# Unread products, column groups of single places, and the copy of the sums in a graph layer

## The diff under test

A step's sums can be preceded by four products whose result nobody reads (19 steps in each of layers 1 to 3); 16 and 6 such products stand ahead of the last two tiles that are turned to columns before a layer. In a two-step take the places 0 to 9 go to the column groups 3, 3, 0, 1, 3, 3, 0, 1, 2, 3 in place of 3, 3, 3, 3, 3, 3, 0, 1, 2, 3. The copy of a finished set of sums moves from behind the first picks' ReLUs of the set's last step to between the two ReLUs of the next step.

```diff
-    def copies_at(l, j):
+    def copy_within(l, j):
 
-        return [s for s in range(NSET[l] - 1) if (1 if s == 0 else last_step(l, s)) == j] if l in MIXED else sets_at(l, j, COPY_BEHIND)
+        return next((s for s in range(NSET[l] - 1) if l in MIXED and last_step(l, s) + 1 == j), None)
...
     LATER_LANE = [(3, s == 0, False) for s in range(SW - G)] + [(0, True, True), (1, True, True), (2, True, True), (3, False, True)]
+    PAIR_LANE = [(3, True, False), (3, False, False), (0, True, False), (1, True, False), (3, False, False), (3, False, False),
+                 (0, False, True), (1, False, True), (2, True, True), (3, False, True)]
+
+    def lane_of(q, s):
+        return (LANE if q < 1 else PAIR_LANE if TAKE_STEPS[q] == 2 else LATER_LANE)[s]
...
                     if step_at(l, j) is not None:
-                        relu(l, step_at(l, j))
+                        relu(l, step_at(l, j), 0)
+                        if copy_within(l, step_at(l, j)) is not None:
+                            parts_copy(l, copy_within(l, step_at(l, j)))
+                        relu(l, step_at(l, j), 1)
                     if l not in MIXED:
-                        for s in copies_at(l, j):
+                        for s in sets_at(l, j, COPY_BEHIND):
                             parts_copy(l, s)
                     beside(l, j)
                     early_copy(l, early_of(l, j - 1))
                     if l in MIXED:
                         first, later = tiles_of(l, j)
                         pick_relus(l, first)
-                        for s in copies_at(l, j):
-                            parts_copy(l, s)
...
             def place_rows(l, T):
 
                 q, s = divmod(T, SW)
-                g, start, stop = (LANE if q < 1 else LATER_LANE)[s]
+                g, start, stop = lane_of(q, s)
...
+            def unread_products(l, j):
+
+                for s in range(NSET[l] - 1):
+                    if last_step(l, s) + FLUSH_BEHIND < j <= last_step(l, s + 1) + FOLD_BEHIND:
+                        pe.wait_ge(flushed, l * (NC + 1) + 4 + ORDER[l]["j", chunks_of(l, s)[-1]])
+                        for i in range(UNREAD):
+                            mm(ps[2][:, 0:P], ident[:, :], ident[:, :], True, True)
+
+            UNREAD = 4
...
                     for T in first:
                         take_rows(l, T)
+                    if l in MIXED:
+                        unread_products(l, j)
                     if step_at(l, j) is not None:
                         group_sums(l, step_at(l, j), places)
...
                 for t in range(NT):
                     r = row_tile(l, t)[1]
 
+
+                    for i in range({8: 16, 9: 6}.get(t, 0)):
+                        mm(ps[0][:, 0:P], ident[:, :], ident[:, :], True, True)
                     pe.wait_ge(row_cut, l * NT + max(t + 1, 8))
```

## The computation

```python
def _gine_layer(x, src, dst, edge_attr, eps, We, be, W1, b1, gamma, beta, W2, b2):
    e = edge_attr @ We + be
    m = jax.nn.relu(x[src] + e)
    agg = jax.ops.segment_sum(m, dst, num_segments=x.shape[0])
    h = ((1.0 + eps) * x + agg) @ W1 + b1
    mu = jnp.mean(h, axis=0)
    var = jnp.mean(jnp.square(h - mu), axis=0)
    h = (h - mu) * jax.lax.rsqrt(var + BN_EPS) * gamma + beta
    h = jax.nn.relu(h)
    return jax.nn.relu(h @ W2 + b2)
```

## Where the time went without the edit

| | before |
|---|---|
| median of 3 runs | 1631.5 us |
| profiled execution, its own time | 1633.64 us |
| span of its profile | 1631.9 us |
| mean granted TensorE clock | 0.958 |
| PE busy | 1454.7 us (89%), 7080 instructions |
| DVE busy | 1174.3 us (72%) |
| ACT busy | 965.6 us (59%) |
| POOL busy | 998.2 us (61%) |
| PE waited for ACT's ReLU of a ring slot | 94.8 us, 108 times |

### One profiled run, no edit

One profiled execution on the slowest core, in us unless ns is written; L12 is line 12 of the kernel. 1 busy time (PEld: TensorE's weight loads), 2 busy tenths in 40 slices (PEclk: granted clock), 3 DMA queues, 4 the chain that ended last, 5 costly groups with the idle time before them and its releaser, 6 DMA issues.

```text
span 1631.9 us, 22242 instructions
## 1 busy us (share of the span) xinstructions
PE 1454.7 (89%) x7080; PEld 637.3 (39%) x7080; DVE 1174.3 (72%) x2385; ACT 965.6 (59%) x1265; POOL 998.2 (61%) x1037
## 2 busy tenths in 40 slices
PE   2686988878999988999999999999999999999797
PEld 2133333334444333333543333345433333344364
DVE  7669787887858787667586876676668776775644
ACT  3544444443557776777477777684677776773221
POOL 2777777776616777777057777772377777740043
PEclk9887989997999999999999999999999999999899
DMA  8766777776647787777278777772687877757453
GB/s 270 204 192 192 205 209 207 209 248 194 185 117 222 220 254 225 233 210 209 70 216 254 238 232 224 222 243 74 183 273 223 233 223 225 225 174 262 161 166 103
DMA packets 118959, 335.81 MB, mean 206 GB/s; under 512 B 22112, under 2 KB 26292, under 8 KB 118582
## 3 DMA queue, kind: packets, MB, share of 16 engines
q0 software_dynamic: 82416, 268.97, 56.3%
q1 hardware_dynamic: 35014, 62.78, 11.8%
q10 hardware_dynamic: 1408, 2.56, 0.5%
HBM read 316.13 MB, written 19.98 MB: 206 GB/s over the span
## 4 chain that ended last, share of the span: by engine, by line
PE 60%; DVE 16%; ACT 10%; issue 6%; POOL 4%; DMA 4%; DVEq 1%; POOLq 0%; SPq 0%; ACTq 0%
PE ps L2047 55%; DVE ring L1185 9%; ACT ring L1800 8%; POOL ring L963 4%; DMA ring<-x_table,idxT 2%; PE ps L2128 1%; PE ps L2222 1%; DVE aggT L1225 1%; DVE ring L1546 1%; DMA x_table<-ring 1%; DMA ring<-in_x 1%; PE ps L2575 0%; ACT zT L1840 0%; DVE ring L1096 0%; DVE lg L1239 0%
## 5 line engine op out<-in xcount | busy, mean ns | idle before, releaser
L963 POOL DMA_INDIRECT ring<-x_table,idxT x978 | 952.5, 974 | 466.6 <-issue 277.8
L1185 DVE SCALAR_TENSOR_TENSOR ring<-ps,wT,ring 128x512 f32<-128x512 f32 x894 | 602.1, 741 | 39.3 <-DMA ring<-x_table,idxT 34.3
L1800 ACT ACTIVATE ring<-ring 128x1536 f32<-128x1536 f32 x310 | 449.6, 1480 | 213.5 <-DVE ring L1185 213.2
L2047 PE MATMUL ps<-ring,onehot 128*32 128x512 f32 x1956 | 380.4, 634 | 73.6 <-ACT ring L1800 70.6
L2047 PE MATMUL ps<-zT,xT 128*32 128x512 f32 (+1 forms) x854 | 306.6, 602 | 28.5 <-ACT ring L1800 20.7
L1840 ACT ACTIVATE zT<-ps 128x512 f32<-128x512 f32 x387 | 220.2, 597 | 125.3 <-PE ps L2047 121.0
L2047 PE MATMUL ps<-ring,zT 128*128 128x512 bf16 x1260 | 292.3, 379 | 0.0
L2047 PEld LDWEIGHTS ps<-ring,zT 128*128 128x128 bf16 x1260 | 121.1, 98 | 152.1 <-issue 21.0
L2047 PE MATMUL ps<-aggT,w 128*128 128x256 f32 (+2 forms) x512 | 151.5, 447 | 5.8 <-DVE aggT L1225 5.8
L2047 PEld LDWEIGHTS ps<-zT,xT 128*32 128x32 f32 (+1 forms) x854 | 64.6, 117 | 206.2 <-issue 107.6
L2047 PE MATMUL ps<-w,zT 128*125 128x512 f32 (+2 forms) x320 | 138.4, 593 | 1.0 <-ACT zT L1958 1.0
(11 more groups left out here) (343 smaller groups left out, 1438.4 us busy)
## 6 DMA issues: line engine op xcount, KB each, us to landing
ring<-x_table,idxT POOLq DMA_INDIRECT x978, 3.7
zT<-slot_table SPq DMA_DIRECT2D x42, 280.0 KB
w<-in_L_gnn_W SPq DMA_DIRECT2D x8, 1024.0 KB, 8.4
ring<-in_L_ffn_W SPq DMA_DIRECT2D x16, 512.0 KB, 9.7
x_table<-ring SPq DMA_DIRECT2D x24, 224.0 KB
x_table<-ring SPq DMA_DIRECT2D x9, 256.0 KB
stage<-in_x ACTq DMA_DIRECT2D x9, 256.0 KB
pair_table<-mix SPq DMA_DIRECT2D x9, 256.0 KB
```

The lines of the kernel that those rows point to most:

```text
L963: gp.indirect_dma_start(out=to, out_offset=None, in_=table[:, :], in_offset=bass.IndirectOffsetOnAxis(ap=idx, axis=0)).then_inc(done, 16)
L1185: ins = v.scalar_tensor_tensor(out=at[:, x, :], in0=terms[:, :], scalar=wT[:, c, u:u + 1], in1=at[:, x, :], op0=ALU.mult, op1=ALU.add)
L1800: a.activation(at, at, ACT.Relu).then_inc(relu_done, 1)
L2047: return nc.tensor.matmul(o, lhsT, rhs, start=start, stop=stop)
```

## Measured

The kernel now needs 1.4% more time.

The changed kernel takes 1653.75 us, the median of 6 runs (1651.97 to 1657.57), against 1630.99 us for the kernel before on the same chips: a ratio of 1.0143, 95% interval 1.0128 to 1.0158. It is slower by 22.8 us.

The account below looks back on a forecast made before the run. PE and gathers were taken as nearly balanced in layers 1 to 3. Per layer 0.6 - 2.5 - 1 - 0.5 = -3.4 us, -10 over three, about -6.5 after the gathers' share: 1625 us, range 1606 to 1648.

Parts of the forecast that it names:

- The opening: Before each layer's takes: the 22 unread products bridge the gap and, at full clock, bring 2 to 3 us a layer back.
- The gathers take up what is lost or gained: Layers 1 to 3: PE savings worth at most a few us a layer before gathers bind; about -10 us shrinks to -6.5.
- The products ahead of the sums: In 19 steps a layer: four unread products each, 57 us of PE in all, about 7.5 us a layer left uncovered.
- The first six groups of a layer: Unread products in the three-step takes, six of 19 steps a layer: mostly covered by PE waits such as 3.24 us.
- The column groups: Two-step takes: places side by side save 0.86 us, 8 times a layer, 20.6 us of PE in all.
- The copy of a finished set of sums between two ReLUs: Moved copy no longer holds the first ReLU back: perhaps 0.5 us a layer gained.
- The drop of the clock behind a wait of 3.24 us: Inside layers 1 to 3: 1 to 2 us a layer back from clock drops like the one behind this PE wait.
- The prediction's strongest way to the other side: No PE slack at added products, gathers hide the column groups' gain; half of 40 us arrives: 1652 us; slower given 0.34.

## Afterwards

### Why the prediction was wrong

The main cause of the outcome is the unread products: PE works them off in order on the path, and 31.7 us of them arrive in the time, 1653.75 us with both kinds and 1622.04 us with neither. What the rest of the change gives, 8.9 us, is well short of that.

- **The opening (predicted: 2 to 3 us a layer gained).** This step failed worst. It said that the 22 unread products ahead of tiles 8 and 9 bridge the gap before the first takes of a layer and give the clock back. PE's gaps of 2.09 and 1.00 us lie ahead of the transposes of tiles 5 to 7; tiles 8 and 9 had their data and were turned without a wait. The products stand ahead of just these two, so they fill no gap: in layer 1 of the trace they run for 5.90 and 1.34 us behind the last wait, on the chain, most of the first 16 at a clock of 0.50. Put alone into the kernel before, they made it 15.0 us slower (1645.89 us, ratio 1.0077 to 1.0121). Nor did they bring the clock back: in layer 1 it rose about 12.5 us behind the first turned tile in both kernels, and it was low for 17 us over the three openings in both. The takes fell from 5.77 to 4.05 us in layer 1 and from 5.61 to 4.05 in layer 3, not in layer 2, because they came later, behind the rise: 3.3 us against 18.1 us of longer openings. The rows of the kernel before had it all: where its waits are, and that there is none ahead of tile 8.
- **The gathers take up what is lost or gained (predicted: they swallow some).** They did so in layer 1 only. There PE had waits for gathered rows, 3.24 us at one place, and the products ahead of the sums cost 1.9 us; in layers 2 and 3 they cost 8.1 and 7.9. The products of the opening alone made the layers 3.9, 6.9 and 2.9 us longer, nearly all that they added up to the first sum (4.8, 6.9 and 2.9). POOL issued without a pause at the opening only because PE freed ring slots in time; with the opening of layer 1 6.5 us longer it stood for 3.99 us. PE and the gathers are coupled through the four slots, and a busy POOL was no sign of slack on PE.
- **The products ahead of the sums (predicted: 19 us of PE a layer, 7.5 of them arriving).** Their price was right: four cost 0.99 us. So was about the share: added where neither kind was, they cost 20.4 us, 6.8 a layer. But its make-up was not as forecast. The first six groups of a layer, in the steps where a picked chunk is spread over three, were called mostly covered, and in layer 3 the first seven groups lost 3.3 us; the next eleven lost 4.6 us, less than forecast, partly since they ran while PE would have waited for the moved copy (that wait fell from 16.8 to 5.7 us). That the mean of the layers came near the forecast is in part luck: by layer it was 1.9, 8.1 and 7.9 us.
- **The column groups (predicted: 20.6 us of PE gone, all counted).** The mechanism was right: two places of 128x32 in different groups start 0.01 us apart, and the new groups alone gave 15.7 us. The term was a quarter too large. One of the eight steps a layer gave nothing, since it sums a set of only two chunks, in which the places in group 3 already ran beside sums (0.86 us a layer); another gave 0.5 us and not 0.86.
- **The copy of a finished set of sums between two ReLUs (predicted: 0.5 us a layer gained).** The wrong way round: alone it cost 7.7 us (ratio 1.0033 to 1.0063), and PE waited for it 28 times, 14.7 us in all. The prediction looked at the ReLU that no longer waits for the copy, not at PE's next set, which starts only when the copy is done. The ReLU had not been held back: ACT was idle for 1.08 us ahead of the copy and 1.81 us behind it.
- **The drop of the clock behind a wait of 3.24 us (predicted: 1 to 2 us a layer back).** Such a wait and such a drop (0.65 in 620 to 624 us) were there in layer 1 only; in layers 2 and 3 of the kernel before the clock was 1.00 from the first sum on. In both kernels with the products ahead of the sums the wait and the drop of layer 1 are gone. That is no proof that the products did it: with the column groups alone the longest waits there were 2.2 and 1.8 us, and the clock did not drop either. With the column groups and the moved copy but no products, a wait of 3.15 us and the drop were there.

The sum from the parts alone: +15.0 (opening) + 20.4 (ahead of the sums) - 15.7 (groups) + 7.7 (copy) = +27.4 us, measured +22.8. Of the 4.6 us between the two, 3.7 are that the opening's products cost 11.3 us on top of the other parts and 15.0 by themselves, and 0.9 that groups and copy together gave 8.9 us and not 8.0. The runs of one kernel spread by 4 to 11 us, so whether these are true overlaps stays open. The prediction's strongest way to the other side, 1652 us, came near the 1653.75 by luck. It named the right engine, but took the gain of the column groups as hidden, and that arrived; and it left out the opening and the copy, which cost 15.0 and 7.7 us alone and were booked as gains.

### What to carry to other kernels

Work that is put in to keep an engine busy helps only while it would wait: look up the instruction ahead of which the engine waits before adding anything nearby. Filler inside the wait of the opening itself was not tried here. Where an operation can be moved in an in-order engine, ask both who waits behind it now and who waits for its result; an operation that fills idle time already is best left there. And test the parts of a bundled change singly: here one part of four was worth 15.7 us and hidden under the other three.

### What the runs showed of the hardware

Products of 128x32 in different column groups of TensorE start 0.01 us apart and run together (1018.51 and 1018.52); in one group each takes its own 0.86 us. The Trainium skill, TensorEngine Tiling (Array Packing), section Tiling Modes, says that different tiles can load weights and multiply in parallel; for the products this trace agrees.

The granted clock fell to 0.50 (1.2 GHz) at the opening, where PE had gaps of 2.10 and 1.00 us with 1.19 us of transposes between them. It rose again about 12.5 us behind the first turned tile, under a stream of products that nobody reads, and as late under the takes in the kernel before. Across the rise 32 instructions of 128 columns took 5.90 us (0.184 us each), the next 12 at 2.4 GHz 1.34 us (0.112 us each). The Trainium skill, TensorE: Matmul & The Clock Gate, section What's actually happening, has the two levels with idle time leading to the lower and work to the higher; the trace agrees on both, and in layer 2 of the kernel before the clock was back at 1.00 for the takes with no filler at all.
